# Order of the prologue, the shared expert's batches and the tail in a gated attention + mixture-of-experts kernel

**Profile.** The page is one execution under the profiler, slowest core; times in us unless marked ns, Lnnn a source line. Parts: engine busy times, 40 slices in busy tenths (PEclk is TensorE's granted clock), DMA queues, the critical chain, the costliest instruction groups (busy, mean ns, idle before and its releaser), DMA issues.

```text
span 278.9 us, 5828 instructions
## 1 busy us (share of the span) xinstructions
PE 250.7 (90%) x1871; PEld 220.0 (79%) x1871; DVE 154.1 (55%) x756; ACT 96.8 (35%) x268; POOL 140.8 (50%) x134
## 2 busy tenths in 40 slices
PE   7389799998859998999999999999999999999880
PEld 2278689997857777988888888888888888888750
DVE  5333877777773323655555555555555555553676
ACT  5255355554240120233333333333333333333100
POOL 3000047777777710266665666666666666655500
PEclk9979999999999999999999999999999999999996
DMA  6999999999997240199999999999999999967794
GB/s 204 392 419 420 330 257 340 395 404 376 347 346 295 98 116 8 32 279 306 296 251 307 285 289 229 313 290 290 259 299 286 259 295 289 246 109 192 180 288 166
DMA packets 38829, 75.15 MB, mean 269 GB/s; under 512 B 5104, under 2 KB 24950, under 8 KB 38800
## 3 DMA queue, kind: packets, MB, share of 16 engines
q1 hardware_dynamic: 29056, 62.83, 70.2%
q0 software_dynamic: 9472, 11.90, 20.3%
q10 hardware_dynamic: 272, 0.07, 0.1%
HBM read 50.82 MB, written 24.97 MB: 272 GB/s over the span
## 4 chain that ended last, share of the span: by engine, by line
PE 30%; DMA 20%; POOL 20%; issue 15%; DVE 9%; ACT 2%; POOLq 1%; SPq 1%; DVEq 0%
POOL acc L421 20%; DMA acc<-ctx_all,tok 15%; PE bank L533 4%; PE bank L438 4%; DMA x_sb<-in_x 3%; PE bank L634 3%; PE bank L456 2%; DMA x_sb<-acc 2%; PE bank L549 2%; PE bank L499 2%; PE bank L509 2%; PE bank L481 2%; PE bank L540 2%; PE bank L525 1%; PE bank L591 1%
## 5 line engine op out<-in xcount | busy, mean ns | idle before, releaser
L421 POOL DMA_INDIRECT acc<-ctx_all,tok x64 | 91.0, 1423 | 73.5 <-ACT ctx_all L784 34.4
L634 PE MATMUL bank<-xT,gu_ring 128*112 128x96 f32 (+1 forms) x768 | 89.4, 266 | 0.6 <-DVE xT L977 0.6
L634 PEld LDWEIGHTS bank<-xT,gu_ring 128*112 128x112 f32 (+1 forms) x768 | 84.0, 183 | 0.9 <-issue 0.8
L410 POOL DMA_INDIRECT slot_rows<-rows,slot x48 | 47.0, 979 | 48.5 <-issue 47.3
L990 DVE TENSOR_TENSOR h<-sg,bank 112x96 f32<-112x96 f32 x64 | 16.2, 253 | 54.0 <-ACT sg L776 48.0
L776 ACT ACTIVATE sg<-bank 112x192 f32<-112x192 f32 x64 | 21.1, 330 | 63.5 <-PE bank L634 63.5
L784 ACT ACTIVATE ctx_all<-bank,wslot 96x256 f32<-96x256 f32 x64 | 30.1, 470 | 34.3 <-PE bank L644 32.0
L643 PE MATMUL bank<-d_main,h 112*96 112x256 f32 x128 | 38.3, 380 | 0.1
L644 PE MATMUL bank<-d_rem,h 96*96 96x256 f32 x128 | 38.2, 379 | 0.0
L977 DVE COPY xT<-bank 128x192 f32<-128x192 f32 x64 | 22.8, 356 | 9.0
L644 PEld LDWEIGHTS bank<-d_rem,h 96*96 96x96 f32 x128 | 20.9, 163 | 6.9
(11 more groups left out here) (142 smaller groups left out, 315.5 us busy)
## 6 DMA issues: line engine op xcount, KB each, us to landing
gu_ring<-in_w_gu SPq DMA_DIRECT2D x32, 704.0 KB, 6.8
d_main<-in_w_d SPq DMA_DIRECT2D x32, 224.0 KB, 7.2
slot_rows<-fill SPq DMA_DIRECT2D x2, 3264.0 KB, 19.3
rows<-slot_rows SPq DMA_DIRECT2D x32, 204.0 KB, 7.6
d_rem<-in_w_d SPq DMA_DIRECT2D x32, 128.0 KB, 8.7
acc<-zeros SPq DMA_DIRECT2D x4, 1024.0 KB
acc<-ctx_all,tok POOLq DMA_INDIRECT x64, 7.0
ctxT_sb<-acc SPq DMA_DIRECT2D x1, 1024.0 KB, 6.5
```

The source lines that it names most:

```text
L410: g.indirect_dma_start(out=slot_rows, out_offset=bass.IndirectOffsetOnAxis(ap=slot[:, b, k:k + 1], axis=0), in_=rows[:, b, :], in_offset=N ...
L421: g.indirect_dma_start(out=accs[k], out_offset=bass.IndirectOffsetOnAxis(ap=tok[:, e:e + 1], axis=0), in_=y[:, e % YRING, :], in_offset=No ...
L634: ins = mm(ps_gu(e % 2)[0:m, c, :], gu_ring[:, e % WRING, k, m0:m0 + m], xT[e % 2][:, k, :], start=(k == 0), stop=(k == KD - 1))
```

**Starting point.**

| What | us |
|---|---|
| device time, median of 3 (range) | 284.44 (282.98 to 286.93) |
| device time of the profiled execution | 280.62 |
| its span | 278.9 |
| busy in the span: TensorE, its weight loads, VectorE, ScalarE, GpSimd | 250.7, 220.0, 154.1, 96.8, 140.8 |
| mean granted TensorE clock (1.0 is full) | 0.985 |
| TensorE busy from 20 to 27, 27 to 34, 34 to 41 | 6.67, 5.62, 6.43 of 7 each |
| TensorE busy from 69 to 76, 76 to 83, 83 to 112 | 5.53 of 7, 4.66 of 7, 25.13 of 29 |
| TensorE busy from 112 to 256, 256 to 279 | 143.9 of 144, 13.4 of 23 |
| load of `ctx` for batches 2 to 7: its issue begins | 8.97 |
| slots of batch 0 ready, first scatter of rows | 36.7, 37.79 |
| last scatter of rows, first row load issued | 98.15, 100.27 |
| first transpose of the expert loop | 110.64 |
| accumulator 0 read: issue, landed; end of the final add | 264.05, 270.29; 276.3 |
| whole accumulator added on VectorE, 128x2048 | 2.29 |

**Computes.**

```python
# x, ctx: (8, 128, 256) f32; 64 experts, 6 chosen per token out of 3 of 8 groups, M=176, capacity 96; shared MS=352
x = x + tanh(g_xattn) * attention(layernorm(x), k=v=concat(ctx, new), wq, wk, wv, wo)   # the cached 128 rows of ctx are both k and v
x = x + tanh(g_ffn) * moe(layernorm(x))
def moe(x):                                   # x: (1024, 256)
    scores = softmax(x @ gate_weight.T)
    ...                                       # best 3 groups, then best 6 experts: topk_w, topk_i
    pos = cumsum(one_hot(flat), axis=0) ...   # rank of the token in its expert
    slot = flat * C + minimum(pos, C - 1)     # C = 96; overflow tokens share slot 95
    buf = zeros(E * C, H).at[slot].set(x[tok])
    out = silu(buf @ Wg) * (buf @ Wu) @ Wd    # per expert
    y = sum(out[slot] * topk_w)
    shared = silu(x @ Sg.T) * (x @ Su.T) @ Sd.T
    return y + shared
```

**Patch.**

- The shared expert's first 6 batches go over three sets of two banks, not two; its up products are split into `shared_up` and `shared_rest`, and batches 0, 1 and 2 of them stand between the attention and routing work of the last batches. Its down product now lands in the first bank of its set.
- VectorE takes the LN1 statistics of batches 2 to 7 after the first softmax sum, and ScalarE their root one turn later.
- The zero rows of `d_rem` are written by GpSimd in its prologue, not by VectorE in the first two turns.
- The last 8 experts use accumulators 0, 1, 2, 0, 1, 0, 1, 0. Accumulators 3, 2 and 1 are read whole in this order, and accumulator 0 in four parts.
- VectorE adds the three whole accumulators first; then, for each of the four parts, the overflow (both batches of the part in one instruction) and the last accumulator.

The helpers `at_least(eng, sem, value)` (wait if value > 0) and `part(n)` (batches 2n and 2n+1) are unchanged. The diff, cut to its core:

```diff
@@ -59,9 +60,14 @@
+LAST_ACCS = (0, 1, 2, 0, 1, 0, 1, 0)
+LAST_READ = 0
+READ_ORDER = (3, 2, 1)
 def acc_of(e):
-    return e % NACC if e < E - 4 else e % 2
+    return e % NACC if e < E - len(LAST_ACCS) else LAST_ACCS[e - E + len(LAST_ACCS)]
@@ -214,15 +220,15 @@
         ps_left = bank[7][:, E:2 * E]
-        ps_later = bank[2][:, :].rearrange("p (b e) -> p b e", b=B)
-        ps_x95 = bank[5][0:E, 0:D]
+        ps_later = bank[6][:, :].rearrange("p (b e) -> p b e", b=B)
+        ps_x95 = bank[7][0:E, 0:D]
         def ps_owT(n):
-            return bank[3 + 4 * n][0:E, :]
+            return bank[6 + n][0:E, :]
         def sh_banks(b):
-            return ((0, 1), (4, 6))[b % 2] if b < SH_EARLY else ((6, 7), (0, 1))[b % 2]
+            return ((4, 0), (1, 2), (3, 5))[b % SH_SETS] if b < SH_EARLY else ((6, 7), (0, 1))[b % 2]
@@ -231,7 +237,7 @@
         def ps_ysh(b):
-            return bank[sh_banks(b)[1]][:, D:2 * D]
+            return bank[sh_banks(b)[0]][:, 0:D]
@@ -355,15 +364,15 @@
-            for k in (2, 3, 0):
+            for k in READ_ORDER:
                 sp.wait_ge(added[k], 16 * adds_of(k))
                 sp.dma_start(acc_sb[k], acc_v[k]).then_inc(acc_in[k], 16)
-            sp.wait_ge(added[1], 16 * adds_of(1))
+            sp.wait_ge(added[LAST_READ], 16 * adds_of(LAST_READ))
             for n in range(PARTS):
-                sp.dma_start(acc_sb[1][:, part(n), :], acc_v[1][:, part(n), :]).then_inc(last_in[n], 16)
+                sp.dma_start(acc_sb[LAST_READ][:, part(n), :], acc_v[LAST_READ][:, part(n), :]).then_inc(last_in[n], 16)
             for n in range(PARTS):
                 sp.wait_ge(fin_ready, n + 1)
-                sp.dma_start(out_v[:, part(n), :], acc_sb[1][:, part(n), :]).then_inc(out_stored, 16)
+                sp.dma_start(out_v[:, part(n), :], acc_sb[LAST_READ][:, part(n), :]).then_inc(out_stored, 16)
             sp.wait_ge(out_stored, 16 * PARTS)
@@ -399,6 +408,8 @@
             pool.wait_ge(cst, CONSTANTS)
+            g.memset(d_rem[REM:REM_PAD, :, :], 0.0).then_inc(pads_ready, 1)
+            pool.wait_ge(pads_ready, 3)
             pool.wait_ge(slots_empty, 32)
@@ -533,8 +544,8 @@
                 ins.then_inc(sh_gu_ps, 1)
-                if b == 1:
-                    pe.wait_ge(e_ready, B)
+            def shared_rest(b):
                 for n in range(2):
@@ -556,7 +567,7 @@
-            for t in range(-1, B + 1):
+            for t in range(-1, B):
                 each(t, keys)
@@ -569,51 +580,66 @@
             pe.wait_ge(sh_in, 48)
             shared_up(0)
+            turn_x2(B - 2)
+            turn_probs(B - 1)
+            positions(B - 3)
+            logits(B - 2)
+            attend(B - 1)
+            pe.wait_ge(k_ready, B)
+            shared_rest(0)
+            attended(B - 1)
+            pe.wait_ge(v_ready, B)
+            shared_up(1)
+            pe.wait_ge(p_ready, B)
+            shared_rest(1)
             turn_x2(B - 1)
             positions(B - 2)
             logits(B - 1)
-            shared_up(1)
+            pe.wait_ge(oT_ready, B)
+            shared_up(2)
+            pe.wait_ge(x1_ready, B)
+            shared_rest(2)
             positions(B - 1)
             shared_down(0)
-            def wait_banks(b):
-                pe.wait_ge(sh_h, 2 * (b - 2) + 2)
-                pe.wait_ge(ysh_ready, b - 1)
+            def shared_next(b):
+                pe.wait_ge(ysh_ready, b - SH_SETS + 1)
+                shared_up(b)
+                shared_rest(b)
             pe.wait_ge(later_ready, 1)
+            pe.wait_ge(e_ready, B)
             mm(ps_later, ones[:, :], later[:, :, :], start=True, stop=True).then_inc(later_ps, 1)
-            wait_banks(2)
-            shared_up(2)
+            shared_next(3)
             pe.wait_ge(pick_ready, 1)
+            pe.wait_ge(over_ready, B)
             for b in range(B):
                 ins = mm(ps_x95, pick[:, b, :], rows[:, b, 0:D], start=(b == 0), stop=(b == B - 1))
             ins.then_inc(x95_ps, 1)
             shared_down(1)
-            wait_banks(3)
-            shared_up(3)
+            shared_next(4)
             shared_down(2)
-            wait_banks(4)
-            shared_up(4)
+            shared_next(5)
+            shared_down(3)
             pe.wait_ge(ow_ready, B)
+            pe.wait_ge(x95_ready, 1)
             for b in range(B):
                 ins = nc.tensor.transpose(ps_owT(b // 4)[:, (b % 4) * P:(b % 4 + 1) * P], ow[:, b, :], ident[:, :])
             ins.then_inc(owT_ps, 1)
-            shared_down(3)
-            wait_banks(5)
-            shared_up(5)
             shared_down(4)
             shared_down(5)
-            pe.wait_ge(pads_ready, 4)
+            pe.wait_ge(pads_ready, 3)
             for s in range(E + 2):
                 turn, up, down = expert_stages(s)
                 if turn:
                     e = s
                     if e % LOAD == 0:
                         pe.wait_ge(xr_in[e % XRING // LOAD], 16 * (e // XRING + 1))
-                    if e == 0:
+                    if e == 1:
                         pe.wait_ge(ysh_ready, SH_EARLY - 1)
@@ -624,8 +650,7 @@
                         pe.wait_ge(w_in[e % WRING // LOAD], 48 * (e // WRING + 1))
-                    if e == 0:
-                        pe.wait_ge(owT_ready, 2)
+                    if e == 1:
                         pe.wait_ge(ysh_ready, SH_EARLY)
@@ -637,24 +662,24 @@
                     pe.wait_ge(h_ready, e + 1)
-                    if e == 1:
-                        pe.wait_ge(x95_ready, 1)
                     at_least(pe, y_ready, e - 1)
                     mm(ps_y(e % 2), h[e % 2][0:MAIN, 0, :], d_main[:, e % WRING, :], start=True, stop=False)
                     mm(ps_y(e % 2), h[e % 2][0:REM_PAD, 1, :], d_rem[:, e % WRING, :], start=False, stop=True
                        ).then_inc(y_ps, 1)
             pe.wait_ge(xT_ready, E)
+            pe.wait_ge(owT_ready, 2)
             for b in range(SH_EARLY, B):
                 shared_up(b)
+                shared_rest(b)
             pe.wait_ge(y_ready, E)
+            shared_down(SH_EARLY, ps_ov(SH_EARLY))
             for n in range(STORES):
                 pe.wait_ge(r_stored[n], 16 * (E // YRING))
             for b in range(B):
-                late = b >= SH_EARLY
-                if late:
-                    shared_down(b, ps_ov(b))
-                ins = mm(ps_ov(b), owT[:, b * P:(b + 1) * P], r_sb[:, :], start=not late, stop=True)
+                if b == B - 1:
+                    shared_down(B - 1, ps_ov(B - 1))
+                ins = mm(ps_ov(b), owT[:, b * P:(b + 1) * P], r_sb[:, :], start=(b < SH_EARLY), stop=True)
                 if b % 2:
@@ -740,7 +766,7 @@
                 each(t, key_T)
-                if t == 0:
+                if t == 1:
                     ln1_root(FIRST, B)
@@ -755,17 +781,14 @@
             a.preload_act_table_set("silu_and_others")
-            shared_silu(0)
-            shared_silu(1)
-            shared_silu(2)
-            act.wait_ge(x95_ps, 1)
-            a.copy(x95[:, :], ps_x95).then_inc(x95_ready, 1)
-            shared_silu(3)
-            shared_silu(4)
+            for b in range(SH_EARLY):
+                shared_silu(b)
+                if b == 3:
+                    act.wait_ge(x95_ps, 1)
+                    a.copy(x95[:, :], ps_x95).then_inc(x95_ready, 1)
             act.wait_ge(owT_ps, 1)
             for n in range(2):
                 a.copy(owT[:, n * T // 2:(n + 1) * T // 2], ps_owT(n)).then_inc(owT_ready, 1)
-            shared_silu(5)
@@ -927,9 +951,6 @@
             ln1_shift(0, FIRST)
-            dve.wait_ge(x_rest, 16)
-            ln1_stats(FIRST, B)
-            ln1_shift(FIRST, B)
             dve.wait_ge(cst, CONSTANTS)
@@ -937,20 +958,23 @@
                 each(t - 2, finish_rows)
+                if t == B + 1:
+                    dve.wait_ge(carry_ready, B + 1)
+                    V.tensor_tensor(later[:, :, :], carry[:, B:B + 1, :].to_broadcast([P, B, E]), carry[:, 1:B + 1, :],
+                                    ALU.subtract).then_inc(later_ready, 1)
+                    shared_h(0)
                 each(t - 2, rank)
                 each(t - 1, logit_max)
                 each(t, score_sum)
-                if t < 2:
-                    half = slice(t * WRING // 2, (t + 1) * WRING // 2)
-                    V.memset(d_rem[REM:REM_PAD, half, :], 0.0).then_inc(pads_ready, 1)
+                if t == 0:
+                    dve.wait_ge(x_rest, 16)
+                    ln1_stats(FIRST, B)
+                    ln1_shift(FIRST, B)
                 each(t - 2, slots)
                 each(t - 1, best_experts)
-            shared_h(0)
-            V.tensor_tensor(later[:, :, :], carry[:, B:B + 1, :].to_broadcast([P, B, E]), carry[:, 1:B + 1, :],
-                            ALU.subtract).then_inc(later_ready, 1)
+            shared_add(0)
             shared_h(1)
-            shared_add(0)
             dve.wait_ge(later_ps, 1)
```

(64 more changed lines are left out.)

**Outcome.** The kernel now needs 3.1% less time.

| | before | after |
|---|---|---|
| device time, median of 10 runs each (range) | 285.65 us (280.61 to 289.84) | 277.10 us (272.25 to 284.02) |
| profiled execution, device time / span | 280.62 / 278.9 | 278.30 / 276.6 |
| ratio to before, 95% interval | | 0.9694, 0.9565 to 0.9822 |

The changed kernel is 3.1% faster, 1.8% to 4.4% by the interval. Runs of one kernel scatter by 9 to 12 us, and of the two profiled executions that of before was among the fastest of its kernel and that of after a little above its median, so their spans differ by 2.3 us where the medians differ by 8.5. The stages have to be compared mark by mark, and over more than one execution.

What follows compares the result with a forecast made beforehand. TensorE was taken to bound the kernel, so a gain must start its expert loop earlier or shorten the tail. Sum: 284.4 - 3.1 - 5.0 + 2.7 = 279.0, taken as 278.8 us as the first batches may recover more; range 275.3 to 283.0.

Steps and rivals of the forecast that it cites:

- Prologue: Before batch 1: TensorE's 4.47 us wait, the slower clock behind it and a 1.98 us memset go; gain about 3.1 us.
- The cap: Third attention can't start before the context load for batches 2 to 7, issued at 8.97, lands at 32.7 us.
- Drain: From 69 to 112 us: shared products fill TensorE's 7.7 us of idle, about 2.7 us stays; gain 5.0 us.
- Tail: After the last whole accumulator lands: overflow adds move behind it, 5.9 us become 8.5 and about 0.1; loss 2.7 us.
- the last scatters would stay where they are: End of the kernel: the new order of accumulators should not move the last scatters; no size given.
- the expert loop is left alone: 112 to 256 us: TensorE works almost without a gap, so a gain must come from an earlier start or after it.

**Why the prediction was right, and which terms were off.**

The forecast was 278.8 us with a range of 275.3 to 283.0; measured were 277.1 us. It gave slightly more weight to a change within 2% than to one faster by more; measured were 3.1%, with 1.8% to 4.4% in the interval. The mechanism held: TensorE bounds the kernel, and idle time ahead of its expert loop was filled. That the time came out within 1.7 us is in part luck: the forecast gain was 5.6 us from a base of 284.4, the measured one 8.5 us from a median of 285.65, and while the prologue's gain was put too low and the tail's loss too high, 3.6 us that the expert loop took longer in the profile weren't in the sum.

The main cause of the gain is that TensorE comes to its expert loop 6.3 to 9.4 us sooner (first transposes at 104.3 us, against 110.6 and 113.7 in two executions of the kernel before), because idle time ahead of it is filled. The loop itself takes the same 140.7 to 141.1 us from first to last transposes wherever its waits for rows are 0.2 us or less, in both kinds of kernel. With the tail and the accumulators put back to the old order, and only the prologue and the drain (the work between the last attention and the expert loop) changed, the time was 275.3 us, ratio 0.968 to before (0.954 to 0.981): the whole gain without the tail.

- Prologue (the late LN1 statistics and the memset no longer stand ahead of batch 1's work), forecast at a gain of 3.1 us, capped by the load of the context for batches 2 to 7: the mechanism was right, the size a little small. The third attention starts at 32.19 us, as the load lands. The fourth stands at 40.9 us, against 43.1 in the first profile of the kernel before, and 44.8, 44.3 and 44.9 in three others with the old prologue: 2.2 to 4.0 us. With the old prologue put back alone, the loop started 4.0 us later and the kernel took 281.6 us, the median of four runs from 278.4 to 291.2. (The changed kernel took 277.1.) The forecast saw the slower clock behind the 4.5 us gap (0.57 from 14 to 18 us), but not that shorter ones can cost the clock too, since in its one profile they did not: behind the gap ahead of the third attention it fell to 0.50 in three of four profiles with the old prologue, and behind the one ahead of the first shared down product in one of the two of the kernel before.
- The cap was real. With the context load issued ahead of the second of the two transfers that fill the slots, the loop started at 100.7 us, not at 104.3, and the kernel took 273.1 us, ratio 0.966 to before (0.950 to 0.983), which the runs can't tell from the 0.969 of the changed kernel; the 3.6 us are read from the profiles. They are more than the wait of 2.64 us for the load, as the 3 us behind it were granted a clock of 0.50, and 1.00 with the load moved. The Trainium skill, "DMA: Bandwidth & Descriptors", section "Queues, rings and completion order", says that on each DMA engine the descriptors of one issuing engine's ring are taken up in ring order. The runs agree: moved ahead of one 3264 KB fill, the load took 18.6 us to land, not 23.8.
- Drain (shared products over three sets of banks fill TensorE's gaps ahead of the loop), forecast at a gain of 5.0 us: mis-sized by less than 1 us. From the fourth attention to the first transposes were 67.5 us, then 63.4: 4.1 us. It is 63.4 to 63.6 us in all six kernels with the new drain, and 68.8 in the second execution of the kernel before, which lost the clock in the gap ahead of the first down product, so the term is 4.1 to 5.4. With the drain alone changed, the time was 279.5 us, ratio 0.987 (0.976 to 0.998). The idle time left in it was forecast at 2.7 us; in the profiles 4.2 us are left (59.2 of 63.4 busy; before, 59.8 of 67.5).
- Tail (VectorE's overflow adds now stand behind the landing of the last whole accumulator), forecast as a loss of 2.7 us: this step failed in size. The chain of VectorE did grow, from 6.0 to 8.0 us and not to 8.6: an overflow add over two batches in one instruction took 0.75 us, where the sum had the 0.87 of the two single ones. And the accumulator's last scatter lands 11.6 us after the loop's last transposes, not 12.7, and its read takes 5.7 us, not 6.2; from the last transposes to the end are 27.9 us, against 27.5 and 27.0. Against these two the loss is 0.4 to 0.9 us. But the old chain isn't always 6.0: with the old tail on the new prologue and drain it was 8.7, as VectorE waited 1.33 and 1.30 us for the last accumulator, and from the last transposes to the end were 29.5 us. So whether the new tail costs or gains isn't shown.
- That the last scatters would stay where they are did not hold. The very last one landed 17.5 us after the loop's last transposes (17.3 to 17.6 in the other three profiles with the new tail), against 14.2 and 13.8 in the two of the kernel before. The new order of accumulators isn't shown to be the cause: with the old order on the new prologue and drain it was 18.5. The cause stays open.
- That the expert loop is left alone was wrong in this execution: it took 144.4 us from first to last transposes, not 140.8, of which 3.0 us are three waits of TensorE for rows, at 188.7, 194.7 and 241.7 us. They came again, at the same places, with the overflow adds moved (2.7 us), and not with the old tail, the old prologue or the context load ahead. Up to its last eight experts the kernel with the old tail runs the same loop, from the same start within 0.2 us, so the tail doesn't bring about the first two. What does wasn't settled.

Together, profile against profile: against the first one of the kernel before, the loop starts 6.3 us sooner, takes 3.6 longer, and the tail takes 0.4 more, which leaves the 2.3 us between the spans. Against the second one the same terms are 9.4, 3.7 and 0.9, which leaves 4.8. Without the longer loop they would be 5.9 and 8.5 us. The medians differ by 8.5, and how often the row waits happen in the other runs of the changed kernel isn't known, so the medians and the profiles can't be balanced more closely with runs that scatter by 9 us.

**What to carry to other kernels.**

An idle stretch of the engine that bounds the kernel costs its own length and, in some executions, the slower clock behind it; look at the granted clock behind every such stretch in two profiles, not one, before you price its removal. When a stage is pulled ahead, list what each of its operands is waiting for in the DMA queue: here one load, placed behind a transfer that wasn't urgent, held the expert loop's start back by 3.6 us, and with two issues exchanged the loop started that much sooner in the profile. At the end of a kernel, work taken out of one engine's chain gives back only the time until another engine or a transfer is waited for: of 3.0 us of adds moved ahead of a landing, 1.2 came back.

**What the hardware showed that was not expected.**

The same kernel, the one before the change, with much the same idle time ran on at clock 1.00 in one execution and fell to 0.50 in another. TensorE was busy 0.62 us of 32 to 34 and 1.43 of 34 to 36 us in the first, 1.15 and 0.89 in the second; the next 2 us were granted 1.00 and 0.50, which are the 2.4 and 1.2 GHz levels. The wait of 2.1 us ahead of the first shared down product did the same: from 86 to 92 us, right behind it, the clock was 1.00 in one execution, and 0.74, 0.50 and 0.91 over three stretches of 2 us in the other. The Trainium skill, "TensorE: Matmul & The Clock Gate", section "What's actually happening", says that what the gate looks at runs freely and isn't set anew with the kernel, so that the moment of its transition varies between runs; the two executions agree with that, though no run here shows its inside.

GpSimd's row for a scatter to an accumulator is mostly 1.41 us long. In the changed kernel with the old tail, the last one began at 257.23 and landed only at 263.7, when the read that waits for it was issued:

```profile
257.23 1.41 POOL L432 DMA_INDIRECT acc<-ctx_all,tok  x1 [1.65 <-issue]
...
263.68 1.90 SPq L372 DMA_DIRECT2D w_sb<-acc  x4
```

The Trainium skill, "Perfetto Trace Analysis", section "DMA Instruction — SWDGE (GPSIMD)", says that such a row ends with the making of the descriptors and not with the movement of the data; the trace agrees.
